# One-hot matrices of a graph attention kernel: a comparison on VectorE in place of distance and clamp on ScalarE

### What does this kernel compute?

```python
# layer 0
msg = xl[src_a] + xr[dst_a] + ee
score = jnp.einsum('ehc,hc->eh', jax.nn.leaky_relu(msg, NEG_SLOPE), att)
smax = jax.ops.segment_max(score, dst_a, num_segments=n)
ex = jnp.exp(score - smax[dst_a])
denom = jax.ops.segment_sum(ex, dst_a, num_segments=n)
alpha = ex / (denom[dst_a] + 1e-16)
out = jax.ops.segment_sum(alpha[:, :, None] * xl[src_a], dst_a, num_segments=n)
...
# layer 1
e = a_s[src] + a_d[dst]
e = jnp.where(e > 0, e, NEG_SLOPE * e)
emax = jax.ops.segment_max(e, dst, num_segments=N)
p = jnp.exp(e - emax[dst])
...
out = jax.ops.segment_sum(xw[src] * alpha[:, :, None], dst, num_segments=N)
```

### What was edited?

Before, `off_nodes` on ScalarE makes |iota - place| tile by tile (three operations of 128x128), and `one_hot` on ScalarE turns a step's 128x384 into relu(1 - distance). After, `one_hot` on VectorE makes each tile by comparing `iota` with `place`, which is now staged without the minus sign; it stands right behind `add_sums` in VectorE's order.

```diff
 def stage(b):
-    act.activation(place[b.slot][:, :], t.rel_k[:, bass.ds(b.no * G, G)], ACT.Copy, scale=-1.0).then_inc(staged, 1)
+    act.activation(place[b.slot][:, :], t.rel_k[:, bass.ds(b.no * G, G)], ACT.Copy).then_inc(staged, 1)
...
-def off_nodes(b, q):
-    if q == 0:
-        act.wait_ge(staged, b.no + 1)
-    if b.reuses:
-        act.wait_ge(agg_made, (b.no - RING) * NG + q + 1)
-    for j in range(GS):
-        s = q * GS + j
-        ins = act.activation(hot[b.slot][:, s, :], t.iota[:, :], ACT.Abs, bias=place[b.slot][:, s:s + 1])
-    ins.then_inc(off_made, 1)
-
-def one_hot(b, q):
-    act.wait_ge(off_made, b.no * NG + q + 1)
-    part = hot[b.slot][:, q * GS:(q + 1) * GS, :]
-    act.activation(part, part, ACT.Relu, scale=-1.0, bias=t.ones[:, 0:1]).then_inc(hot_made, 1)
...
 # ScalarE's batch
 for q in range(NG):
-    later(b, q, 4, off_nodes)
     later(b, q, 3, keep_turned)
-    later(b, q, 4, one_hot)
...
 # VectorE
-def before_weigh(c, cc, q, wins):
+def one_hot(b, q):
+    if q == 0:
+        dve.wait_ge(staged, b.no + 1)
+    if b.reuses:
+        dve.wait_ge(agg_made, (b.no - RING) * NG + q + 1)
+    for j in range(GS):
+        s = q * GS + j
+        ins = dve.tensor_scalar(hot[b.slot][:, s, :], t.iota[:, :], place[b.slot][:, s:s + 1], None, ALU.is_equal)
+    ins.then_inc(hot_made, 1)
+
+def before_weigh(b, c, cc, q, wins):
     if cc:
         add_sums(cc, q, wins[q])
+    if b.exists():
+        later(b, q, 4, one_hot)
     if c and q == 1:
         chain_tiles(c)
```

More of the change, by code:

```diff
@@ L645, in edges @@
         prepared, staged = sem("prepared"), sem("staged")
-        off_made, hot_made, hot_turned, hotT_made = sem("off_made"), sem("hot_made"), sem("hot_turned"), sem("hotT_made")
+        hot_made, hot_turned, hotT_made = sem("hot_made"), sem("hot_turned"), sem("hotT_made")
         msg_made, msg_added = sem("msg_made"), sem("msg_added")
@@ L848, in _ @@
             act.wait_ge(prepared, PREPARED)
[L849 to L853, removed]
+            for q in range(3):
+                keep_turned(FIRST, q)
             if edge:
@@ L1180, in batch @@
                         later(b, q, 1, add_rows, new[q])
-                    before_weigh(c, cc, q, wins)
+                    before_weigh(b, c, cc, q, wins)
                     if edge and b.exists():
@@ L1189, in batch @@
                     after_reduce(c, cc, q, kept)
+            for q in range(4):
+                one_hot(FIRST, q)
             if edge:
```

### Where does the old version spend its time?

The page is one execution under the profiler, slowest core; times in us unless marked ns, Lnnn a source line. Parts: engine busy times, 40 slices in busy tenths (PEclk is TensorE's granted clock), DMA queues, the critical chain, the costliest instruction groups (busy, mean ns, idle before and its releaser), DMA issues. The chain is left out here.

```text
span 5143.5 us, 108308 instructions
## 1 busy us (share of the span) xinstructions
PE 3651.7 (71%) x22363; PEld 3267.8 (64%) x22364; DVE 3300.6 (64%) x10062; ACT 2857.5 (56%) x8314; POOL 3193.8 (62%) x3427
## 2 busy tenths in 40 slices
PE   0588888788888888887873577666676666667662
PEld 0377777777777777777752466666566666666562
DVE  3577777777777777777776455555555555555557
ACT  0366666566666666666631456665556656565650
POOL 0277666666666666666610377777777777777771
PEclk9799999989999999999975566666656666666665
DMA  4344444434444444444312222222222222222223
GB/s 64 82 100 99 95 96 96 98 92 95 96 98 95 96 97 93 97 97 96 92 43 68 72 57 57 57 56 56 56 56 56 57 57 56 56 56 56 56 57 82
DMA packets 455453, 391.39 MB, mean 76 GB/s; under 512 B 307634, under 2 KB 397590, under 8 KB 455226
## 3 DMA queue, kind: packets, MB, share of 16 engines
q0 software_dynamic: 108096, 239.02, 21.0%
q1 hardware_dynamic: 347130, 150.41, 11.7%
HBM read 373.02 MB, written 16.11 MB: 76 GB/s over the span
## 5 line engine op out<-in xcount | busy, mean ns | idle before, releaser
L705 POOL DMA_INDIRECT gatv_rows<-table,gatv_idx x1614 | 1586.0, 983 | 774.1 <-issue 524.0
L705 POOL DMA_INDIRECT gat_rows<-table,gat_idx x1614 | 1535.8, 952 | 568.3 <-issue 514.3
L930 PE MATMUL gat_agg<-gat_val,gat_hot 128*128 128x144 f32 x3540 | 834.3, 397 | 1.2 <-DVE acc L1130 1.2
L888 PE MATMUL gatv_msg<-we,gatv_attrT 128*128 128x132 f32 x3540 | 777.4, 303 | 14.7 <-ACT gatv_hotT L807 7.0
L930 PEld LDWEIGHTS gat_agg<-gat_val,gat_hot 128*128 128x128 f32 x3540 | 761.1, 292 | 4.6 <-issue 1.8
L930 PE MATMUL gatv_agg<-gatv_val,gatv_hot 128*128 128x201 f32 x3540 | 753.9, 352 | 3.1 <-DVE acc L1130 3.1
L890 PE MATMUL gatv_msg<-xr,gatv_hotT 128*128 x3540 | 734.4, 291 | 0.0
L812 ACT ACTIVATE gatv_mes<-gatv_mes 128x384 f32<-128x384 f32 x590 | 306.3, 519 | 673.5 <-DVE gatv_mes L996 643.4
L996 DVE TENSOR_TENSOR gatv_mes<-gatv_msg,gatv_rows 128x396 f32<-128x396 f32 x590 | 329.2, 558 | 525.1 <-POOLq L712 273.9
L930 PEld LDWEIGHTS gatv_agg<-gatv_val,gatv_hot 128*128 128x128 f32 x3540 | 637.3, 206 | 4.7 <-issue 4.1
L888 PEld LDWEIGHTS gatv_msg<-we,gatv_attrT 128*128 128x128 f32 x3540 | 574.1, 202 | 71.0 <-ACT gatv_hotT L807 35.5
(11 more groups left out here) (290 smaller groups left out, 5631.4 us busy)
## 6 DMA issues: line engine op xcount, KB each, us to landing
gatv_attrT<-in_attrT SPq DMA_DIRECT2D x590, 96.0 KB
gatv_val<-in_attr SPq DMA_DIRECT2D x590, 96.0 KB
gatv_rows<-table,gatv_idx POOLq DMA_INDIRECT x1614
gat_rows<-table,gat_idx POOLq DMA_INDIRECT x1614
gat_res<-resets_r SPq DMA_DIRECT2D x118, 60.5 KB
gatv_res<-resets_r SPq DMA_DIRECT2D x118, 30.2 KB
table<-gatp_stage SPq DMA_DIRECT2D x7, 476.0 KB, 3.1
gatm_own<-table POOLq DMA_DIRECT2D x7, 476.0 KB, 4.3
```

The lines of the kernel that those rows point to most:

```text
L705: pool.indirect_dma_start(rows[:, at:at + RW], None, lay.table, bass.IndirectOffsetOnAxis(idx[slot // HALF][:, slot % HALF * GS + j:slot % ...
L888: pe.matmul(out, attrT[q][:, j * P:(j + 1) * P], t.we[:, :, :].rearrange("k h r -> k (h r)"), start=True, stop=False)
L930: ins = pe.matmul(agg[q % 2][:, 0:VW], hot[c.slot][:, s, :], val[c.slot][:, s, :], start=j == 0, stop=j == GS - 1)
```

### What were the times without the change?

| | before |
|---|---|
| timed, median of 3 | 5142.85 us |
| profiled execution, its own time | 5145.54 us |
| span of the profile | 5143.5 us |
| PE busy | 3651.7 us (71%) |
| DVE busy | 3300.6 us (64%) |
| ACT busy | 2857.5 us (56%) |
| POOL busy | 3193.8 us (62%) |
| `hot` distances on ACT, L789, both layers | 577.4 + 574.8 us |
| `hot` clamps on ACT, L796, both layers | 357.7 + 357.1 us |

### What did the forecast say?

VectorE, together with GpSimd's gathers, was taken to set the pace in both loops. 5143 us plus 425 us of comparisons less 170 us absorbed gave about 5400 us, 5240 to 5560 us in 8 of 10 cases.

### What happened to the run time?

New time over old: 1.172, so slower.

The kernel took 6026.47 us (four runs, 6025.82 to 6030.4) against 5143.56 us before: a ratio of 1.172, 95% interval 1.170 to 1.174. The profiled execution took 6030.4 us, its span is 6028.5 us.

The account below looks back on a forecast made before the run.

Parts of the forecast that it names:

- VectorE has little slack: Both loops: VectorE with GpSimd's gathers sets the pace; about 4 us a batch of its idle time takes no work.
- The strongest way to the other side: GpSimd alone holds the pace, VectorE's waits absorb all comparisons: 5120 us; faster by over 0.2% was given 0.07.
- ScalarE's relief: 1867 us of distances and clamps leave ScalarE, counted as worth nothing, since no VectorE wait that matters ends in them.
- What one comparison costs: 15 added comparisons a batch on VectorE, 0.12 us each in a run of three: 1.8 us a batch, 425 us.
- What the waits absorb: VectorE's waits for sums and maxima's start values, together 409 us, and part of that for gathered rows: 170 us absorbed.
- The round trip: Fifth step's `hot` comes after register loads, TensorE starts later, lengthening the maxima's round trip in the second loop; no separate size.

### Why was the prediction wrong: the right sign, a comparison sized too small, and a round trip put in the wrong place?

**The main cause.** Moving the comparison to VectorE cost 883 us by two things that add up. The first is VectorE's own time: with the comparisons made on VectorE into a spare tile that nothing reads, and `hot` still made on ScalarE, the kernel took 5642.3 us against 5146.1 us, 496 us more. The second is a new circle in the steps of the second loop: the comparison stood right behind the addition of a step's sums, TensorE's transposition of its result stood ahead of the next step's sums, and VectorE waited for those. With nothing changed but `hot` made five steps ahead in place of four, the kernel took 5652.7 us against 6026.5 us, 374 us less, and TensorE's wait for `hot` in the second loop fell from 953 to 16 us. 496 and 374 make 870 of the 883 us. The split belongs to this order of VectorE: with the comparison ahead of the addition of the sums, where VectorE would have waited, the kernel took 5558.4 us, only 412 us more than before. It also holds what TensorE's clock took or gave back on the way, which no run separates.

**VectorE has little slack, so added work on it shows.** This was right. The prediction took VectorE and the gathers on GpSimd together for the pace, and it took about 4 us of idle time at each batch's start for register loads that nothing can fill. The idle time ahead of each batch's first operation stayed, 525 us before and 514 us after in the first loop. VectorE was busy for only 64% of the span, and still 496 us of some 700 us of added work came through. The strongest way to the other side, that GpSimd alone holds the pace, failed: in the second loop GpSimd waited 36 us for VectorE to free a place in the ring before, and 652 us after.

**ScalarE's relief is worth nothing.** No run speaks against this. 1867 us of distances and clamps went off ScalarE; with them left on it and the comparisons added beside, the kernel took 5642.3 us, and with them gone and `hot` made five steps ahead it took 5652.7 us. How much of the quickest order's 5558.4 us is owed to the relief was not tried.

**What one comparison costs.** This step failed. The prediction estimated 0.12 us for each comparison in a row of three, 1.8 us a batch, from a 1920-column operation of 1.15 us and a lone 128-column one of 0.23 us. Measured from the first comparison of a step to the next operation it was 0.59 us for three, 0.20 us each, so 3.0 us a batch and about 700 us over 236 batches, where 425 us were put down. The estimate would have held for a comparison with a constant: against a constant it was 0.13 us each, and with spare comparisons of that kind the kernel took 5497.4 us, 145 us less than with the operand per partition. The 1920-column operation that the estimate leaned on compared with a constant; this one reads a value per partition. The Trainium skill, on the page "Vector Engine (DVE) Microarchitecture Reference", section 5.2, puts a built-in operation at about 75 ns fixed after queue overlap and 1.04 ns a column at the plain rate. For 128 columns an estimate from that page is 208 ns at the plain rate and 142 ns at twice it; the two measured values, 0.20 and 0.13 us, lie near the one and the other. Whether the operand per partition costs a fixed time or slows every column was not tried: only one width was run.

**What the waits absorb.** This was about right. The prediction counted 170 us as absorbed. About 700 us of work cost 496 us, so some 200 us went into waits: with the spare comparisons that for the sums in the first loop fell from 121 to 21 us and that for the maxima's start values in the second from 93 to 10 us. The second loop's wait for the sums, which the prediction also listed, hardly moved, 196 to 189 us.

**The round trip.** This step failed where it mattered. The prediction saw that `hot` made on VectorE ties TensorE to it, but it looked only at the fifth step of a batch, whose `hot` now comes after the register loads, and feared for the round trip of the maxima. TensorE does wait there, but no cost of it shows: the wait for the maxima's start values fell from 93 to 24 us with the change, and with the comparison moved ahead of the addition of the sums TensorE still waited 672 us for `hot` in the second loop, 619 us of it once a batch, and the kernel took 5558.4 us, the quickest of all that make `hot` by comparison. The circle that costs runs inside the batch. In the profile after, an addition of sums at 4509.18 us is followed by the comparison at 4509.41, the transposition at 4510.15, the next sums at 4510.85 and the next addition at 4512.64 us: 3.46 us for a step. In the second loop VectorE waited for the sums in 354 of 590 steps, 433 us in all. The prediction named the comparison's place behind the sums, and did not follow the chain on through TensorE's order and back to the next addition. The first loop has the same order but mostly hides it: apart from the batches' starts TensorE waited for `hot` for only 3 us there, against 292 us in the second loop, and making `hot` five steps ahead took 0.3 us off its batch, against 2.95 us. A likely reason, from the order of its operations, is that VectorE has a multiplication and a reduction of about 0.55 us each more in every step there, and the added rows besides, so that TensorE is back before VectorE comes to the next addition.

**TensorE's clock.** The prediction left it out. In the middle of the second loop it was granted at 0.64 before, 0.50 after and 0.61 with `hot` made five steps ahead, so it followed the order of the work. At 0.50, which is 1.2 GHz throughout, a step's transpositions took 0.90 us and its sums 1.65 us; with the comparison ahead of the addition of the sums they took 0.55 and 0.90 us in a step late in a batch. So an estimate of the clock's share in the circle's 3.46 us, from these four figures, is up to 1.1 us. No run changed the clock without changing the waits, so the two are not told apart.

### What carries over to other kernels?

When an operation moves to another engine, write down who waits for its result and go on until the chain comes back to that engine: if it comes back within one step, the step can be no shorter than the circle, even where both engines look idle. Producing one step earlier, or ahead of the wait and not behind it, cut 374 and 468 us here without touching an operation. And price small operations on a full engine by the distance of their starts in a row of the same kind, with the same kind of operand: of the 0.20 us here an estimated 0.08 us are the columns, at the rate of the 1920-column operation of 1.15 us, and the operand per partition took some 0.06 us.

### What did the runs show of the hardware that was not expected?

- A 128x128 comparison in float32 in a row of three took 0.20 us with a value per partition and 0.13 us with a constant, into the same tiles at the same place in VectorE's order.
- The pause of VectorE at each batch's start is spent on three register loads, each of five or six values. From the kernel before, line by line (ns min/median/max):

```profile
L1133 DVEq TENSOR_LOAD <-step_rows x238: 327/1414/1436, 249.6 to 5053.9; - x119
```

```profile
L985 DVEq TENSOR_LOAD <-step_rows x475: 511/1167/1187, 228.2 to 5055.1; - x159
```

At a median of 1.17 to 1.41 us each, one of the first and two of the second make about 3.75 us a batch, which no engine's busy time counts.
